# A selective-scan block with its mixture of experts: the decayed product moves from VectorE to GpSimd and all four engine programs are reordered

**Trace summary.** One profiled execution on the slowest core, in us unless ns is written; L12 is line 12 of the kernel. 1 busy time (PEld: TensorE's weight loads), 2 busy tenths in 40 slices (PEclk: granted clock), 3 DMA queues, 4 the chain that ended last, 5 costly groups with the idle time before them and its releaser, 6 DMA issues.

```text
span 3561.6 us, 61489 instructions
## 1 busy us (share of the span) xinstructions
PE 3215.8 (90%) x21120; PEld 2593.2 (73%) x21120; DVE 2555.3 (72%) x5449; ACT 1789.9 (50%) x3075; POOL 1622.7 (46%) x1564
## 2 busy tenths in 40 slices
PE   5888998998999899899989989999679999999999
PEld 3666676676676676667667666767479899989999
DVE  5778777887877877787877778777555555555554
ACT  2555555565565556556555655656443333333333
POOL 1455544455545445545544544554563232323333
PEclk7999999999999999999999999999889999999999
DMA  2222322222222222223222222222400000000000
GB/s 71 87 68 73 89 66 76 74 76 70 65 85 76 64 77 79 61 68 87 72 69 72 78 61 69 84 76 76 152 1 13 8 13 8 14 8 13 8 13 7
DMA packets 204376, 207.02 MB, mean 58 GB/s; under 512 B 21760, under 2 KB 160704, under 8 KB 203296
## 3 DMA queue, kind: packets, MB, share of 16 engines
q1 hardware_dynamic: 204064, 202.95, 19.3%
HBM read 187.69 MB, written 15.20 MB: 57 GB/s over the span
## 4 chain that ended last, share of the span: by engine, by line
PE 55%; DVE 26%; issue 9%; ACT 4%; POOL 3%; DMA 1%; SPq 0%; DVEq 0%; ACTq 0%; POOLq 0%
PE bank L609 8%; PE bank L771 6%; PE bank L772 6%; PE bank L773 6%; PE bank L450 5%; DVE x_t L1309 5%; PE bank L452 4%; PE bank L451 4%; PE bank L572 4%; PE bank L553 4%; PE bank L523 2%; DVE mix L1250 2%; DVE x_t L1289 2%; PE bank L592 2%; DVE dtx L1228 2%
## 5 line engine op out<-in xcount | busy, mean ns | idle before, releaser
L1309 DVE SCALAR_TENSOR_TENSOR x_t<-bank,cw,x_t 128x511 f32<-128x511 f32 (+2 forms) x768 | 572.2, 745 | 95.2 <-ACT x_t L896 85.0
L1779 POOL TENSOR_TENSOR hid_lo<-hid,hid_hi 128x256 fp32r<-128x256 f32 x384 | 284.7, 741 | 643.8 <-ACT hid_hi L1032 643.8
L1672 POOL TENSOR_TENSOR z_t<-z_t,x_t 128x512 f32<-128x512 f32 x256 | 333.6, 1303 | 462.4 <-DVE x_t L1289 462.4
L912 ACT ACTIVATE bank<-bank 128x512 f32<-128x512 f32 x512 | 282.3, 581 | 456.3 <-PE bank L537 455.0
L609 PE MATMUL bank<-wout,z_t 128*128 128x256 f32 x2048 | 500.3, 388 | 2.6 <-POOL z_t L1672 2.6
L771 PE MATMUL bank<-h_hi,wgu_hi 128*128 128x256 f32 x1536 | 443.0, 288 | 10.4 <-issue 10.4
L1042 ACT ACTIVATE hid<-bank 128x256 f32<-128x256 f32 x384 | 147.1, 383 | 595.3 <-PE bank L773 595.1
L772 PE MATMUL bank<-h_lo,wgu_hi 128*128 128x256 f32 x1536 | 436.9, 284 | 0.0
L609 PEld LDWEIGHTS bank<-wout,z_t 128*128 128x128 f32 x2048 | 385.0, 193 | 70.5 <-issue 11.0
L773 PE MATMUL bank<-h_hi,wgu_lo 128*128 128x256 f32 x1536 | 435.5, 283 | 0.0
L1530 DVE TENSOR_TENSOR hid<-hid,bank 128x256 f32<-128x256 f32 x384 | 161.6, 421 | 351.5 <-PE bank L773 300.0
(11 more groups left out here) (214 smaller groups left out, 7699.9 us busy)
## 6 DMA issues: line engine op xcount, KB each, us to landing
grow<-exp_cs SPq DMA_DIRECT2D x448, 128.0 KB, 3.7
wx_raw<-in_w_in SPq DMA_DIRECT2D x64, 512.0 KB, 4.2
wz_raw<-in_w_in SPq DMA_DIRECT2D x64, 512.0 KB, 4.0
wout<-w_out_norm SPq DMA_DIRECT2D x56, 512.0 KB, 3.4
wgu_raw<-in_wgu SPq DMA_DIRECT2D x4, 1536.0 KB, 14.0
x_ln<-in_x SPq DMA_DIRECT2D x8, 512.0 KB, 4.7
wout<-in_w_out SPq DMA_DIRECT2D x8, 512.0 KB, 4.0
rows_m<-cs_parts SPq DMA_DIRECT2D x256, 6.0 KB
```

Of the source, the lines that this page charges most:

```text
L1309: v.scalar_tensor_tensor(out=at[:, shift:SUP], in0=bp[:, 0:SUP - shift], scalar=cw[:, GT * g + i, HALO - shift:HALO - shift + 1], in1=at[: ...
L1672: pool.tensor_tensor(z_t[:, k % 2, :, at], z_t[:, k % 2, :, at], x_t[:, k % 2, :, at], ALU.mult).then_inc(p_gate, 1)
L1779: pool.tensor_tensor(hid_lo[:, m % HIDS, :], hid[:, m % 3, :], hid_hi[:, m % HIDS, :].bitcast(F32), ALU.subtract).then_inc(ff_lo, 1)
```

**Old kernel.**

- median of 3 runs: 3555.38 us (3550.29 to 3567.24)
- the profiled execution: 3563.45 us, span 3561.6 us
- PE, PE weight loads, busy: 3215.8 us (90%), 2593.2 us (73%)
- DVE, ACT, POOL, busy: 2555.3 us (72%), 1789.9 us (50%), 1622.7 us (46%)
- chain that ended last: PE 55%, DVE 26%, issue 9%, ACT 4%, POOL 3%

**Reference program.**

```python
# x: (4, 1024, 256); D_INNER = 4096 = 64 heads of 64; D_STATE = 128; CHUNK = 128
h = layernorm(x) * (1 + ca) + sa
z, xbc, dt = split(h @ W_in)                     # 4096, 4096 + 2*128, 64 columns
xbc = silu(causal_conv1d(xbc, conv_w) + conv_b)  # 4 taps
x_, Bm, Cm = split(xbc); dt = softplus(dt + dt_bias)
dA_cs = cumsum(dt * A)                           # within each chunk of 128 positions
dtx = dt[..., None] * x_
L = exp(where(tril, dA_cs[i] - dA_cs[j], -inf))
Y = einsum('cign,cjgn,cijgh,cjghp->cighp', Cm, Bm, L, dtx)
decay = exp(dA_cs[:, -1:] - dA_cs)
states = einsum('cjgn,cjgh,cjghp->cghpn', Bm, decay, dtx)    # decay * dtx: the decayed product
# states are carried from chunk to chunk: state = exp(dA_cs[-1]) * state + states[c]
Y = Y + einsum('cign,cghpn,cigh->cighp', Cm, carried_state, exp(dA_cs))
y = (Y + D * x_) * silu(z)
x = x + ga * ((y * rsqrt(mean(y * y) + EPS) * norm_w) @ W_out)
# then layernorm, a router over 32 experts (top 8, inner size 96) and the expert layer, added with gb
```

**Patch.** The product `dtx_dec` is no longer made by VectorE from the turned x in PSUM with a table `dt_dec`; GpSimd makes it from `dtx` in SBUF with the table of decays, so it now waits for `dtx`. TensorE turns the next x when `dtx` is done, where it waited for both products. The order of operations in the programs of TensorE, ScalarE, VectorE and GpSimd is new, and the preparation steps of the next block and the norm of the last one are spread over more slots, in smaller portions; the DMA queue issues its loads and stores of the preparation in other slots. The expert stage is untouched. Tables of names that only follow the new order are left out below.

```diff
@@ -518,7 +518,6 @@
                     pe.wait_ge(a_sx, GT * (k + 1))
                 if n > 0:
                     pe.wait_ge(d_dx, n)
-                    pe.wait_ge(d_dec, passed(n))
                 for i in range(GT):
                     mm = pe.transpose(bt_[:, i * P:(i + 1) * P], x_t[:, k % 2, i, c * P:(c + 1) * P], ident_sb[:, :])
                 mm.then_inc(t_mm, 1)
...
@@ -582,7 +581,7 @@
                     return
                 k, c = divmod(n, CH)
                 sc, g = divmod(k, NGRP)
-                pe.wait_ge(d_dec, passed(n) + 1)
+                pe.wait_ge(p_dec, passed(n) + 1)
                 if g == 0 and c == 0:
                     pe.wait_ge(*act_pro(sc, "bt"))
                 if c == 0:
...
@@ -675,8 +674,8 @@
                 if not 0 <= n < UNITS:
                     return
                 sc, u = divmod(n, CH * NGRP)
-                now = {8: "ht0", 9: "ht1", 10: "dt", 12: "b", 13: "c", 16: "gram", 17: "bt", 20: "cs", 21: "last", 22: "ct",
-                       24: "pt0", 25: "pt1"}
+                now = {8: "ht0", 9: "ht1", 10: "dt", 12: "b", 13: "c", 17: "gram", 18: "cs", 20: "last", 21: "pt0", 22: "pt1",
+                       24: "ct", 25: "bt"}
                 if u in now and sc + 1 < NSUP or u == 5 and sc > 0:
                     pe.wait_ge(d_st, passed(n) + 1)
                 if u == 5 and sc > 0:
...
@@ -706,25 +705,25 @@
 
             for k in range(-3, NIT + 2):
                 n = CH * k
-                differences(n + 1)
+                state_in(n)
+                project(n - 1)
+                differences(n + 2)
+                slot_end(n)
                 state_out(n + 1)
-                slot_end(n)
                 x_tile(k + 1, 1)
-                project(n - 1)
+                project(n)
                 state_in(n + 1)
                 chunk_out(n + 1)
-                differences(n + 2)
+                differences(n + 3)
                 slot_end(n + 1)
                 x_tile(k + 1, 2)
-                turn_x(n + 3)
-                project(n)
                 state_out(n + 2)
                 state_in(n + 2)
-                differences(n + 3)
+                turn_x(n + 3)
+                project(n + 1)
                 chunk_out(n + 2)
-                project(n + 1)
+                slot_end(n + 2)
                 x_tile(k + 1, 3)
-                slot_end(n + 2)
                 state_out(n + 3)
                 differences(n + 4)
                 project(n + 2)
...
@@ -735,12 +734,12 @@
                 state_out(n + 4)
                 turn_x(n + 4)
                 z_tile(k + 1, 2)
+                z_tile(k + 1, 3)
                 turn_x(n + 5)
-                z_tile(k + 1, 3)
                 chunk_out(n + 4)
+                differences(n + 5)
+                turn_x(n + 6)
                 x_tile(k + 2, 0)
-                state_in(n + 4)
-                turn_x(n + 6)
             sum_squares(NSUP - 1)
 
 
...
@@ -977,39 +976,39 @@
                 pro(0, name)
             for k in range(-3, NIT + 2):
                 n = CH * k
-                silu_z(k, 3)
-                tap(k + 1, 0)
-                grown(n + 1, 0)
-                square(k - 1, 0)
-                grown(n + 1, 1)
-                square(k - 1, 1)
-                slot(n)
                 tap(k + 1, 1)
                 outs(k, 1)
+                grown(n + 3, 0)
+                slot(n + 1)
+                tap(k + 1, 2)
+                square(k - 1, 1)
+                silu_x(k + 1, 1)
                 square(k - 1, 2)
-                grown(n + 2, 0)
-                slot(n + 1)
-                grown(n + 2, 1)
-                tap(k + 1, 2)
-                grown(n + 3, 0)
                 grown(n + 3, 1)
-                silu_x(k + 1, 0)
+                slot(n + 2)
                 tap(k + 1, 3)
-                slot(n + 2)
                 grown(n + 4, 0)
                 grown(n + 4, 1)
+                silu_x(k + 1, 3)
+                silu_x(k + 1, 0)
+                silu_x(k + 1, 2)
                 square(k - 1, 3)
-                silu_x(k + 1, 2)
-                silu_x(k + 1, 1)
-                silu_x(k + 1, 3)
                 silu_z(k + 1, 0)
+                silu_z(k + 1, 1)
                 if k > -2:
                     wx_high(k + 2)
-                silu_z(k + 1, 1)
                 silu_z(k + 1, 2)
+                silu_z(k + 1, 3)
                 silu_bc(k)
+                grown(n + 5, 0)
+                grown(n + 5, 1)
+                square(k, 0)
+                tap(k + 2, 0)
                 wz_high(k + 2)
                 outs(k + 1, 0)
+                slot(n + 4)
+                grown(n + 6, 0)
+                grown(n + 6, 1)
             def route_exp(base):
                 act.wait_ge(prep, base * N_PREP + PR_SHIFT)
                 act.activation(ex, lg, ACT.Exp).then_inc(pr_act, 1)
...
@@ -1166,9 +1164,6 @@
                     step(v.tensor_copy(part(1), by(cs_mid[:, :])))
                 elif name == "pa2":
                     step(v.tensor_tensor(part(2), by(cs_r[:, :]), by(cs_mid[:, :]), ALU.subtract))
-                elif name == "dtdec":
-                    v.wait_ge(*act_pro(sc, "decays"))
-                    step(v.tensor_tensor(dt_dec[:, sc % 2, :], dt[:, sc % 2, :], decays[:, sc % 2, 1, :], ALU.mult))
                 elif name in ("t0", "t1"):
                     half = int(name[1])
                     v.wait_ge(*pe_pro(sc, f"pt{half}"))
...
@@ -1225,19 +1220,8 @@
                 v.wait_ge(t_mm, n + 1)
                 if n >= 2:
                     v.wait_ge(y_mm, n - 1)
+                    v.wait_ge(p_dec, passed(n - 1))
                 v.tensor_tensor(heads3(dtx[:, n % 2, :]), heads3(bt_[:, :]), heads_bc(dt[:, sc % 2], c, g), ALU.mult).then_inc(d_dx, 1)
-
-            def decayed(n):
-
-                if not 0 <= n < UNITS or is_last_chunk(n):
-                    return
-                k, c = divmod(n, CH)
-                sc, g = divmod(k, NGRP)
-                v.wait_ge(t_mm, n + 1)
-                if n >= 2:
-                    v.wait_ge(s_mm, passed(n - 1))
-                v.tensor_tensor(heads3(dtx_dec[:, n % 2, :]), heads3(bt_[:, :]), heads_bc(dt_dec[:, sc % 2], c, g),
-                                ALU.mult).then_inc(d_dec, 1)
 
             def mixed(n, q):
 
...
@@ -1319,75 +1303,72 @@
                 if not 0 <= n < UNITS:
                     return
                 sc, u = divmod(n, CH * NGRP)
-                now = {2: ("st0", "st3"), 4: ("ag0", "ve"), 6: ("xh", "xh"), 8: ("h0", "h0"), 9: ("h1", "h1"), 10: ("raw", "edge"),
-                       12: ("u", "den"), 13: ("b0", "b2"), 14: ("c0", "c2"), 16: ("gram", "rec"), 18: ("dt", "floor"),
-                       20: ("cs", "r"), 21: ("lg0", "mid"), 22: ("pa1", "pa2"), 24: ("t0", "dtdec"), 25: ("t1", "t1")}
+                now = {0: ("st0", "st1"), 1: ("st2", "st3"), 2: ("ag0", "ve"), 5: ("xh0", "xh1"), 6: ("xh2", "xh3"),
+                       8: ("h0", "h0"), 9: ("h1", "h1"), 10: ("raw", "abs"), 11: ("edge", "edge"), 12: ("u", "zz"),
+                       13: ("b0", "b2"), 14: ("den", "rec"), 15: ("c0", "c2"), 17: ("gram", "floor"), 18: ("cs", "pa0"),
+                       19: ("r", "pa2"), 20: ("lg0", "lg1"), 21: ("t0", "t0"), 22: ("t1", "t1")}
                 if u == 5 and sc > 0:
                     mean_square(sc - 1)
                 if u in now and sc + 1 < NSUP:
                     pro_at(sc + 1, *now[u])
-                if u == 8 and sc > 0:
-                    normed(sc - 1)
+                if u in (8, 9, 11, 14) and sc > 0:
+                    normed(sc - 1, (8, 9, 11, 14).index(u))
 
             def mean_square(sc):
                 v.wait_ge(ss_mm, sc + 1)
                 v.tensor_scalar(ssq[:, :], bs[:, 0:CH], 1.0 / DI, EPS, ALU.mult, ALU.add).then_inc(d_ssq, 1)
 
-            def normed(sc):
+            def normed(sc, c):
                 v.wait_ge(p_rms, sc + 1)
                 v.wait_ge(a_acc, 2 * (sc + 1))
-                for c in range(CH):
-                    ins = v.scalar_tensor_tensor(out=x_mid[:, c, :], in0=x_mid[:, c, :], scalar=rms[:, c:c + 1],
-                                                 in1=ga_row[:, sc // 2, :], op0=ALU.mult, op1=ALU.mult)
-                ins.then_inc(d_mid, 1)
+                v.scalar_tensor_tensor(out=x_mid[:, c, :], in0=x_mid[:, c, :], scalar=rms[:, c:c + 1],
+                                       in1=ga_row[:, sc // 2, :], op0=ALU.mult, op1=ALU.mult).then_inc(d_mid, 1)
 
             for k in range(-3, NIT + 1):
                 n = CH * k
-                turned(n + 2)
-                mixed(n + 2, 0)
-                conv(k + 1, 2, 0)
-                mixed(n + 2, 1)
-                scaled_out(n + 2)
-                conv(k + 1, 2, 1)
-                decayed(n + 3)
-                state_sum(n + 2)
+                turned(n + 3)
                 conv(k + 1, 2, 2)
                 y_of(n + 2)
-                mixed(n + 3, 0)
```

(108 more changed lines are left out.)

**Predicted.** TensorE's work plus stalls for a late VectorE bound the first stage. Of 153 us taken from VectorE, 60 to 80%, about 105 us, counted as gain, nothing for the expert stage: 3450 us, range 3370 to 3535 us.

**After the run.** Change in run time: -3.1%.

The kernel after takes 3448.41 us (median of 4 runs, 3445.87 to 3453.63), against 3558.4 us (3550.29 to 3567.24) for the kernel before beside it. The ratio is 0.969, 95% interval 0.9671 to 0.9709: 110 us or 3.1% faster. The prediction was 3450 us.

What follows compares the result with a forecast made beforehand.

Steps and rivals of the forecast that it cites:

- What bounds the stage: First stage: TensorE, busy 1279 of 1400 us, bounds it by its own work plus stalls where VectorE comes late.
- What leaves VectorE: First stage: 108 products of 686 ns leave VectorE in 1200 us, 74.1 us; over 64 iterations 153 us.
- Which wait goes, and why: TensorE's largest wait, for dtx (20.5 us), stood right behind the product that is taken from VectorE.
- the earlier release of the turned x: First stage: TensorE can turn the next x one product earlier; no size of its own given.
- The sum: 60 to 80% of the 153 us lies on the path, about 105 us; nothing for the expert stage; about 3450 us.
- The dealing out of the preparation: Preparation in smaller portions shortens the stretches in which VectorE lags behind; no size given.
- GpSimd's price: GpSimd gets the products, some 128 us in 1200, and is still only about 61% busy.
- The way to the other side: GpSimd's product follows dtx behind gatings; TensorE's state matmul stalls 1.3 us an iteration, 83 us, half given back: about 3597 us.

**Why the time was right and its reason was not.**

**The main cause.** The new order of the engines' loops makes the kernel faster, and it is what lets the move of the product pay. With the loops in the new order and nothing else changed, the kernel took 3504.1 us beside 3563.7, a ratio of 0.984, so 60 of the 110 us. With the product alone moved to GpSimd, at the nearest places of the old order, it took 3606.6 us, 51 us slower than before. In the new order and with the new preparation the same move is worth 47 us (3495.4 to 3448.4 us), and with the old preparation about 28 us (ratios of 0.984 and 0.976).

**What bounds the stage: right.** The prediction saw TensorE's work plus stalls in which VectorE comes late. TensorE's idle time in 1400 us fell from 120.5 to 78.5 us, and after the change, too, the waits from 1000 to 2200 us are all for VectorE (32.3 us for the scaled output, 31.0 us for the convolution).

**What leaves VectorE: right gross, too large net.** The prediction took 153 us off it and left the durations of all its other instructions as they were. Its busy time fell by 98.7 us. VectorE's other work became longer: the 128 edge additions of 3 elements went from a mean of 225 ns to 529 ns, 39 us in all, the 28 steps of the layernorm from 665 to 989 ns, 9 us. Neither reads PSUM, and GpSimd is now busy for 1846.5 us instead of 1622.7. Not all of this is the product's doing: in the new order and preparation with the product still on VectorE the edge additions already took 393 ns and the layernorm steps 1020 ns. From there the move took 106.4 us off VectorE (2563.0 to 2456.6 us), for 153.1 us of products; 17 us of what is missing lies in the edge additions (393 to 529 ns).

**Which wait goes, and why: wrong.** The prediction put the loss of the largest wait, TensorE's for dtx, down to the product in front of it. With the product still on VectorE and made behind dtx, in the new order, and with TensorE's turn waiting for both, that wait is gone as well. So the new order removed it, and the earlier release of the turned x, the second gain that the prediction named, had nothing left to save there. What the move shortened in the new order was the wait for the convolution, 104.3 to 54.5 us.

**The sum: right number by luck, wrong split.** The prediction counted 60 to 80% of the 153 us of products as lying on the path, about 105 us, and 110 us were measured. But the product's share is 47 us, 31% of the 153 us, and that only in the new order; the new loops carry 60 us, for which the sum had no term. The two errors cancel. The dealing out of the preparation, named without a number, is worth 24 us: with the old one the kernel took 3471.9 us. These shares are not independent, and do not add up: the preparation's 24 us are measured with the product on GpSimd, and with it on VectorE the kernels with the old and the new preparation lie at 0.984 and 0.982 of the time before.

**GpSimd's price: right.** About 128 us in 1200 and 61% busy were expected; 113 products took 118.8 us (1058 ns each) and it is busy for 874 of 1400 us, 62%.

**The way to the other side: real, but not here, and only in part by its mechanism.** A new stall of 1.3 us an iteration for the product, 83 us in all and half of it given back, was named as the strongest risk, giving 3597 us. The move alone in the old order took 3606.6 us, near that time, but TensorE waited only 32 us for the product there. More came through VectorE and through TensorE's clock. In the last block an edge addition of 3 elements took 2.08 us while GpSimd split the z weights, and TensorE waited 2.79 us for the state sum behind it. Right behind this wait TensorE's granted clock stood at 0.50 for a while, in every iteration; the iteration grew from 36.0 to 38.2 us, half of it idle time and half busy time. Over the whole execution the granted clock was 0.964 instead of 0.979. The prediction had no term for the clock. In the kernel after, TensorE waits 19.3 us for the product over the whole stage, and its granted clock is 0.971.

**What stays open.** Which engine's order carries the 60 us was not separated. Nor was it shown why the new order leaves fewer stalls. GpSimd's loop alone cannot be taken over: beside the old order of the other three it made the kernel with the moved product 195 us slower than before (3759.0 us), with 127 us of waiting for mix and a granted clock of 0.955. Orders of TensorE, VectorE or ScalarE taken over one by one, and other places for the moved product in the old order, were not tried; with a better place the move alone might cost less.

**What to carry to other kernels.**

When work is moved between engines that each run in a fixed order, cost the move and the order apart: the same move was +51 us in the old order and -47 us in the new one. A list of waits shows where the price falls due, not its cause; a wait that vanishes may have gone for the order's sake. And count what the new owner's instructions do to the old owner: operations of VectorE with two inputs in SBUF can stand still for as long as a GpSimd instruction runs, so put them where GpSimd pauses, or give them an operand in PSUM. Look at TensorE's granted clock as well as at its waits: in the kernel with only the product moved about half of the loss was busy time of TensorE at a lower clock.

**What the runs showed of the hardware.**

A VectorE instruction with two inputs in SBUF can be held until the GpSimd instruction beside it has ended. The addition of 3 elements takes 146 ns at the least and 2259 ns at the most in the kernel with only the product moved, and where it took 2.08 us it ended 20 ns behind GpSimd's 2.35 us instruction. The same 128x512 product on VectorE took 675 to 692 ns with one input in PSUM and 691 to 2580 ns with both in SBUF. The convolution line, which reads PSUM, stays at a mean of 745 or 746 ns in every kernel here. Not every instruction without a PSUM operand is held: the statistics of the layernorm, with one input in SBUF, took 415 to 428 ns in the kernel before,

```profile
L1090 DVE BATCH_NORM_STATS2 stats<-x_ln x32: 415/427/428, 4.6 to 1989.7; 128x6 f32<-128x256 f32 x32
```

although 20 of the 32 started while a GpSimd instruction ran.

The Trainium skill, "SBUF — State Buffer", section "SBUF: two separate sides", says that VectorE and GpSimd share one pair of SBUF ports, held by whoever starts first for a whole instruction while the other fully blocks, and counts VectorE's operations with two SBUF inputs among those that need it, against a GpSimd operation that reads SBUF. The trace agrees for the addition and the product, which have two SBUF inputs (2.08 us and up to 2580 ns).

The wait is mutual: with VectorE making the product from SBUF, GpSimd's scaling of the state rose in the last block to a mean of 1196 ns, from 1045 ns in the kernel with the product made from PSUM, and the longest of the whole stage from 1345 to 1501 ns.

TensorE's granted clock fell to 0.50, 1.2 GHz instead of 2.4, behind waits of 2.8 us that came once in an iteration, in the last block of the kernel with only the product moved; with waits of at most 1.6 us in the same block of the kernel before it stayed at 1.00. The projection's matmuls started 0.43 us apart at the lower level and 0.23 us apart at the full one.
